# First attention layer: per-group maxima sent from ScalarE's queue, products turned ahead of the last maximum, later batches loaded behind the first group

## The chip, the core and the metric

The kernel runs on one core of a Trainium2 chip. The metric is the device time of one execution in microseconds, the median over several runs. A core has TensorE (PE; its weight loads are listed apart as PEld), VectorE (DVE), ScalarE (ACT), GpSimd (POOL) and SyncE (SP, which here only starts DMAs and waits). DMAs started by SP, by ACT and by POOL stand in three different queues (q1, q10 and q0 in the profile) and are carried by the same 16 DMA engines.

## What is computed

The reference is two layers over x of shape (4, 512, 256), each a cross attention and a feed forward block. Only the first attention, which the kernel calls layer 0's, is touched:

```python
xq = _layernorm(x, ln_w)                      # x is itself a layernorm's result
q = (xq @ Wq).reshape(B, S, H, D)             # H = 16 heads of D = 16
kv = (style_tokens @ Wkv).reshape(B, -1, 2, H, D)
k, v = (kv[:, :, 0], kv[:, :, 1])
scores = jnp.einsum('bshd,blhd->bhsl', q, k) / np.sqrt(D)
scores = jnp.where(kvm > 0, scores, NEG)
attn = jax.nn.softmax(scores, axis=-1)
out = jnp.einsum('bhsl,blhd->bshd', attn, v)
...
return out @ Wo
```

Behind it come a top-2-of-8 experts block, a banded attention with 16 heads of 64, and a gated feed forward block with quantised activations. Their code is the same before and after.

## The kernel before

All engines' programs are written out by hand and tied together by semaphores; each stage is a block, and the next begins when all engines have left it. The first stage is `attention_l0`. It treats the work as 16 groups: 4 batches times 4 groups of 4 heads, group i having buffer i % 4. For each group the scores are computed twice. The first time, 16 matmuls (`fill`, L474) write score tiles of 128 queries by 512 keys into one of three PSUM banks, and VectorE takes each tile's row maximum (`maximum`, L638). The maxima of a group are split into two float32r parts by GpSimd (`split_max`, L362), turned by VectorE (`turn_max`, L644), and sent to DRAM and fetched back as two extra rows of the query operand `qs` (`put_max`, L293 and L296). The second time, `s2` (L485) computes the transposed scores with the negative maximum already added by those rows, ScalarE takes the exponential (`exps`, L575), and `pv` (L494) multiplies by the values into the bank O_BANK. The fetched rows must be there for the first `s2` of a group.

Operands come the same way: queries and keys of a batch are projected, split into a high and a low part, stored to DRAM (`store`, L255: the queries from SP, the keys from GpSimd), and loaded per group in another layout (`load`, L284 and L285). A load is 8 DMAs: for `qs` and for `ks`, for each of two halves, one of 16 rows and one of 34 (`qs`) or 36 (`ks`) rows. `R_MAX` = 50 and `R_END` = 52, `DH0` = 16.

In the loop, iteration i does four steps c = 0..3. In step c TensorE does `fill(i+2, 4c)`, `s2` of the next step in two halves with a fill between them, `fill(i+2, 4c+2)`, `pv(i, c)`, then perhaps a projection or an output projection, and `fill(i+2, 4c+3)`. A fill may be written when the tile three items before has been read. So the first `s2` of group i+1 comes in step 3 of iteration i. VectorE takes the maxima in the same order and, in step 0 behind its first maximum, does `normalise(i-1)`: it turns the products of the last group out of O_BANK (L651, which frees the bank for `pv(i, 0)`), takes the reciprocal (L653), multiplies (L655) and turns again (L658). `turn_max(i+1)` follows the second maximum. SP's order at the end of iteration i is: the stores of a batch's queries if there are any, `load(i+4)` once `pv(i, 3)` is done, then `put_max(i+2)`. So the maxima wait on SP behind a load's issues and lie behind the load in its queue.

At the start ScalarE's queue brings wk, the first batch's context and wv; behind `high_q(0)` it starts the contexts of batches 1 to 3, the rest of the key mask and wo (L560 to L564). SP waits for the first batch's stores (L280) and loads groups 0 to 3. TensorE waits for the identity matrix (L498) ahead of its first matmul. The lines of `put_max` in the order in which SP goes through them:

```python
sp.wait_ge(maxT_ready, i + 1)
...
sp.dma_start(turned, mpartsT[:, n, :]).then_inc(max_out[n], 16)
sp.wait_ge(max_out[n], 16 * (i // NBUF + 1))
for h in HALVES:
    sp.dma_start(rows(qs[n], h, R_MAX, R_END).bitcast(F32), max_scr[n, 2 * h:2 * h + 2]).then_inc(max_in[n], 16)
```

Of the kernel before, what the change touches and what calls it, by code (L numbers as in the profile page):

```python
# [13 lines left out]
F32 = mybir.dt.float32  # L14
# [7 lines left out]
B, S, D = 4, 512, 256  # L22
# [154 lines left out]
def attention_l0(nc, psum, x_tok, ident, x_dram, xmask_dram, ctxT_dram, kvmask_dram, ln_w_dram, wq_dram, wk_dram, wv_dram, wo_dram,  # L177
# [16 lines left out]
    with ExitStack() as ctx:  # L194
# [57 lines left out]
        def store(engine, scr, order, b, m, done):  # L252

            for r, part in enumerate(order):
                engine.dma_start(scr[b, m * HEADS:(m + 1) * HEADS, r * DH0:(r + 1) * DH0], parts[part][:, m].bitcast(F32)).then_inc(done, 16)  # L255

        @block.sync
        def _(sp):
            sp.dma_start(x_tok[:, 0:TPB], x_dram[0].rearrange("(t p) d -> p t d", p=P)).then_inc(x_in, 16)
            sp.dma_start(kv_i[:, 0:S], kvmask_dram[0:S].partition_broadcast(P)).then_inc(kv_in, 16)  # L260
            sp.dma_start(xmask_i[:], xmask_dram).then_inc(kv_in, 16)
            sp.dma_start(lnw[:], ln_w_dram).then_inc(q_in, 16)
            sp.dma_start(wq[:], wq_dram.rearrange("(k p) n -> p k n", p=P)).then_inc(q_in, 16)
            for b in range(1, B):
                sp.dma_start(x_tok[:, b * TPB:(b + 1) * TPB], x_dram[b].rearrange("(t p) d -> p t d", p=P)).then_inc(x_in, 16)

            def store_q(b):
                for m in range(KC):
                    sp.wait_ge(q_lo_ready, b * KC + m + 1)
                    store(sp, q_scr, Q_ROWS, b, m, q_out)  # L270

            def load(i):
                n, (b, g) = i % NBUF, divmod(i, NG0)
                if i >= NBUF:
                    sp.wait_ge(pv_done, (i - NBUF + 1) * TPB)
                if i == NBUF:
                    sp.wait_ge(rows_out, 16 * (B + 2))
                if g == 0:
                    sp.wait_ge(k_out, STORED * (b + 1))
                    sp.wait_ge(q_out, STORED * (b + 1))  # L280
                for tile, scr, again, end in ((qs[n], q_scr, AGAIN["q"], R_MAX), (ks[n], k_scr, AGAIN["k"], R_END)):
                    heads = scr[b].rearrange("(g p h) r n -> g h r p n", p=NP, h=2)
                    for h in HALVES:
                        sp.dma_start(rows(tile, h, 0, DH0).bitcast(F32), heads[g, h, again * DH0:(again + 1) * DH0]).then_inc(loaded[n], 16)  # L284
                        sp.dma_start(rows(tile, h, DH0, end).bitcast(F32), heads[g, h, 0:end - DH0]).then_inc(loaded[n], 16)  # L285

            def put_max(i):
                n = i % NBUF
                sp.wait_ge(maxT_ready, i + 1)
                if i >= NBUF:  # L290
                    sp.wait_ge(max_in[n], (i // NBUF) * MAX_IN)
                turned = max_scr[n].rearrange("a j (t c q) -> c (a j t) q", c=4, q=32)
                sp.dma_start(turned, mpartsT[:, n, :]).then_inc(max_out[n], 16)  # L293
                sp.wait_ge(max_out[n], 16 * (i // NBUF + 1))
                for h in HALVES:
                    sp.dma_start(rows(qs[n], h, R_MAX, R_END).bitcast(F32), max_scr[n, 2 * h:2 * h + 2]).then_inc(max_in[n], 16)  # L296

            store_q(0)
            sp.wait_ge(rows_out, 16 * 3)
            for i in range(NBUF):  # L300
                load(i)
            put_max(0)
            store_q(1)
            put_max(1)
            for i in range(NGRP0):
                if i < 2 * NG0 and i % NG0 == 3:
                    store_q(2 + i // NG0)
                if i + NBUF < NGRP0:
                    load(i + NBUF)
                if i + 2 < NGRP0:  # L310
                    put_max(i + 2)

        @block.gpsimd
        def _(pool):
# [78 lines left out]
        def _(pe):  # L393
# [19 lines left out]

            def turn_h(b, k):
                ps = take(number["h", b, k])
                pe.wait_ge(hn_ready, b + 1)
                for t in range(TPB):
                    last = nc.tensor.transpose(ps[:, t * P:(t + 1) * P], hn[:, b * TPB + t, k * P:(k + 1) * P], ident[:])
                last.then_inc(item_psum, 1)
# [75 lines left out]
                                            probs[:, c % 2, j, :], start=c == 0, stop=c == TPB - 1)  # L495
                last.then_inc(pv_done, 1)

            pe.wait_ge(built, 2)  # L498
            pe.wait_ge(w_in, 32)
            for b in range(2):  # L500
                for phase in PHASES:
# [32 lines left out]
        def _(act):  # L534
# [22 lines left out]
            mask_value(0, S)  # L557
            high_k(0)
            high_q(0)
            act.dma_start(ctxT[:, 1], ctxT_dram[1].rearrange("(k p) n -> p k n", p=P)).then_inc(ctx_in[1], 16)  # L560
            act.dma_start(kv_i[:, S:], kvmask_dram[S:].partition_broadcast(P)).then_inc(kv_rest, 16)
            act.dma_start(wo[:], wo_dram).then_inc(wo_in, 16)
# [4 lines left out]
            high_k(1)  # L567
            high_q(1)

            def exps(i, c, p):  # L570
                step = i * TPB + c
                act.wait_ge(s2_psum, step * NP + p + 1)
                if p == 0 and step >= 2:
                    act.wait_ge(pv_done, step - 1)
                nc.scalar.activation(probs[:, c % 2, 2 * p:2 * p + 2], psum[:, S2_FIRST + 2 * p:S2_FIRST + 2 * p + 2], ACT.Exp).then_inc(probs_ready, 1)  # L575

            for i in range(NGRP0):
                for c in range(TPB):
                    exps(i, c, 0)
                    exps(i, c, 1)  # L580

        @block.vector
        def _(dve):
# [59 lines left out]
                dve.wait_ge(parts_ready, i + 1)  # L643
                v.transpose(mpartsT[:, i % NBUF], mparts[:, i % 2].bitcast(F32)).then_inc(maxT_ready, 1)  # L644

            def normalise(i):

                dve.wait_ge(pv_done, (i + 1) * TPB)
                if i:
                    dve.wait_ge(normalised, i)  # L650
                v.transpose(turned[:].rearrange("p c e -> p (c e)"), psum[:, O_BANK]).then_inc(o_read, 1)  # L651
                dve.wait_ge(o_read, i + 1)
                chain.step(v.reciprocal(inv[:], turned[:, :, DH0]))  # L653
                weight = inv[:].unsqueeze(2).to_broadcast([P, S // SLOT, DH0])
                chain.step(v.tensor_tensor(turned[:, :, 0:DH0], turned[:, :, 0:DH0], weight, ALU.mult))  # L655
                if i >= 2 * NG0:
                    dve.wait_ge(item_psum, read(number["y", i // NG0 - 2, 1]))
                v.transpose(attnT[:, i % (2 * NG0)], turned[:].rearrange("p c e -> p (c e)")).then_inc(normalised, 1)  # L658
# [28 lines left out]
            for i in range(NGRP0):  # L687
                for c in range(TPB):
                    maximum(i + 2, 4 * c)
                    if c == 0 and i:  # L690
                        normalise(i - 1)
                    maximum(i + 2, 4 * c + 1)
                    if c == 0:
                        turn_max(i + 1)
                    maximum(i + 2, 4 * c + 2)
                    if c % 2 == 0 and i < 2 * NG0:
                        keep(2 + i // NG0, PHASES[i % NG0], c // 2)
                    if c % 2 and i % NG0 == 3 and i > NG0:
                        add_output(i // NG0 - 1, c // 2)
                    maximum(i + 2, 4 * c + 3)  # L700
            normalise(NGRP0 - 1)
            for t in range(TPB):
                n = number["last", t]
                dve.wait_ge(item_psum, read(n))
# [1065 lines left out]
```

## Time and profile before

| what | us |
|---|---|
| median of 3 runs | 1693.77 (1691.42 to 1694.56) |
| the profiled execution's own time | 1701.34 |
| its span in the trace | 1699.5 |
| first stage in the trace: first block, until SP starts the next stage's loads | 0 to 378.8 |
| of this, ahead of the first score tile | 0 to 60.1 |
| of this, iterations 0 to 15 with their tail | 94 to 378 |

The profile shows one execution. Busy times are shares of the span: PE 73%, DVE 49%, ACT 34%, POOL 22%. These are averages over stages with different limits, so the argument is read from stretches of the first stage alone: its timeline, the waits in it, and the DMA queues in it. Times are microseconds from the span's start. In a timeline row the first number is the start, the second the duration of what was merged, "x" the count, and the bracket the idle time ahead of it with what ended it.

### The profile page before, as it was taken

The page shows a single profiled execution, that of the slowest core. Times are in us where ns is not written, and L with a number is a line of the kernel's source. Part 1 is how long each engine was busy: PE and PEld are TensorE (multiplying, and loading weights), DVE is VectorE, ACT ScalarE, POOL GpSimd, SP SyncE. Part 2 cuts the span into 40 slices and gives each one's busy share as a digit, 9 for nine tenths or more (in the row PEclk, how much of TensorE's full clock was granted, in tenths as well). Part 3 has the DMA queues.
Part 4 walks back from the last instruction along what each step waited for, and adds up shares of the span by engine and source line. Part 5 has one row for each costly group of instructions (what it writes and reads, how often), then busy time and mean ns, then how long its engine had stood idle before and what let it go on. Part 6 is the DMA issues. An engine that isn't in the chain of part 4 may idle for free. (4 is left out here: it accounts for less than half of the span.)

```text
span 1699.5 us, 21715 instructions
## 1 busy us (share of the span) xinstructions
PE 1247.8 (73%) x7490; PEld 924.2 (54%) x7490; DVE 826.9 (49%) x1547; ACT 584.1 (34%) x1266; POOL 377.6 (22%) x349
## 2 busy tenths in 40 slices
PE   3599898975099999971178888897888887493027
PEld 2233333444099999961156676675667666472016
DVE  6478677634011111107646636645663664536881
ACT  1035344431033233322144434434443442334340
POOL 3121010000600000007513403321340332002700
PEclk8689796795599999995599999999999999797559
DMA  6422223116455555525111111101111110000001
GB/s 190 123 85 82 71 81 102 58 41 199 167 187 183 186 187 184 184 74 200 41 38 38 38 26 32 43 14 37 38 38 26 35 41 1 0 0 0 0 1 50
DMA packets 63456, 132.62 MB, mean 78 GB/s; under 512 B 10912, under 2 KB 31520, under 8 KB 63232
## 3 DMA queue, kind: packets, MB, share of 16 engines
q1 hardware_dynamic: 52304, 103.75, 19.9%
q0 software_dynamic: 9136, 23.61, 4.5%
q10 hardware_dynamic: 1920, 3.93, 0.7%
q8 instruction: 66, 1.08, 0.3%
q14 instruction: 30, 0.25, 0.1%
HBM read 88.52 MB, written 25.95 MB: 67 GB/s over the span
## 5 line engine op out<-in xcount | busy, mean ns | idle before, releaser
L1212 POOL TENSOR_TENSOR pr<-pr,inv 128x512 f32<-128x512 f32 (+1 forms) x128 | 159.3, 1254 | 390.4 <-DVE inv L1406 390.3
L1343 ACT ACTIVATE pr<-psum,nmax 128x256 f32<-128x256 f32 (+1 forms) x256 | 133.1, 527 | 221.8 <-DVE nmax L1401 221.8
L638 DVE TENSOR_REDUCE nmax<-psum 128x1 f32<-128x512 f32 x256 | 159.9, 679 | 47.2 <-PE psum L474 47.1
L575 ACT ACTIVATE probs<-psum 128x1024 f32<-128x1024 f32 x128 | 124.6, 1022 | 155.0 <-PE psum L485 154.8
L990 ACT ACTIVATE hidT<-psum,b1T 128x128 f32<-128x128 f32 x312 | 89.4, 369 | 184.3 <-PE psum L954 184.2
L1257 PE MATMUL psum<-k_hilo,q_hilo 128*128 128x256 f32 (+1 forms) x256 | 105.6, 413 | 63.7 <-DVE k_hilo L1393 57.2
L954 PE MATMUL psum<-xT,w 128*128 128x128 f32 x1248 | 147.9, 277 | 0.0
L954 PEld LDWEIGHTS psum<-xT,w 128*128 128x128 f32 x1248 | 144.5, 194 | 0.3 <-DVE xT L1000 0.3
L965 PE MATMUL psum<-w_all,hidT 128*128 x624 | 141.0, 379 | 0.0
L474 PE MATMUL psum<-ks,qs 50*128 50x512 f32 x256 | 112.4, 578 | 36.6 <-DMA ks<-k_scr 27.8
L1401 DVE TENSOR_REDUCE nmax<-psum 128x2 f32<-128x512 f32 (+1 forms) x128 | 105.3, 823 | 68.5 <-PE psum L1260 66.8
L1007 DVE TENSOR_TENSOR y<-psum,b 128x256 f32<-128x256 f32 x39 | 16.6, 425 | 250.0 <-PE psum L965 250.0
L1426 DVE COPY prT<-psum 128x512 f32<-128x512 f32 (+1 forms) x128 | 103.8, 811 | 49.2 <-PE psum L1271 49.2
L965 PEld LDWEIGHTS psum<-w_all,hidT 128*128 128x128 f32 x624 | 115.7, 190 | 14.1
L1572 PE MATMUL psum<-wdT,gate 128*128 128x256 f32 x192 | 43.5, 391 | 101.6 <-ACT gate L1594 101.6
L474 PEld LDWEIGHTS psum<-ks,qs 50*128 50x128 f32 x256 | 46.3, 222 | 128.0 <-DVE nmax L638 72.1
L1282 PE MATMUL psum<-prT,v 128*64 128x128 f32 x1280 | 99.8, 286 | 0.2
L1271 PE MATMUL psum<-ident,pr 128*128 128x128 f32 x640 | 94.6, 280 | 6.8 <-DVE prT L1426 6.8
L1257 PEld LDWEIGHTS psum<-k_hilo,q_hilo 128*128 128x128 f32 x256 | 51.1, 200 | 84.3 <-issue 74.5
L1572 PEld LDWEIGHTS psum<-wdT,gate 128*128 128x128 f32 x192 | 37.7, 197 | 107.5 <-ACT gate L1594 102.1
L494 PE MATMUL psum<-probs,vaug 128*32 128x512 f32 x512 | 84.4, 738 | 10.3 <-DVE turned L651 9.5
L1271 PEld LDWEIGHTS psum<-ident,pr 128*128 128x128 f32 x640 | 78.6, 145 | 15.1 <-issue 8.4
(275 smaller groups left out, 2298.7 us busy)
## 6 DMA issues: line engine op xcount, KB each, us to landing
w<-in_w SPq DMA_DIRECT2D x39, 1024.0 KB, 5.0
q_lohi<-q_hilo SPq DMA_DIRECT2D x64, 256.0 KB, 3.7
w_all<-in_w SPq DMA_DIRECT2D x8, 1024.0 KB, 12.0
xs_scr<-zeros POOLq DMA_DIRECT2D x8, 624.0 KB, 6.8
xs<-xs_scr SPq DMA_DIRECT2D x39, 128.0 KB, 4.9
ys_scr<-y POOLq DMA_DIRECT2D x39, 128.0 KB, 2.0
ks<-k_scr SPq DMA_DIRECT2D x32, 144.0 KB
qs<-q_scr SPq DMA_DIRECT2D x32, 136.0 KB
```

Source lines behind the costliest of these rows:

```text
L474: nc.tensor.matmul(ps, rows(qs[n], h, 0, R_MAX)[:, p, t * P:(t + 1) * P], rows(ks[n], h, 0, R_MAX)[:, p, :], start=True, stop=True).then_i ...
L575: nc.scalar.activation(probs[:, c % 2, 2 * p:2 * p + 2], psum[:, S2_FIRST + 2 * p:S2_FIRST + 2 * p + 2], ACT.Exp).then_inc(probs_ready, 1)
L638: v.tensor_reduce(nmax[:, i % NBUF, at:at + 1], got("max", i, s), AX.X, ALU.max, negate=True).then_inc(item_read, 1)
L954: last = nc.tensor.matmul(ps_h[j % 2][:, m], w1_bufs[j % NB][:, k, m * P:(m + 1) * P], xT[:, j % 2, k], start=k == 0, stop=k == KC - 1)
L965: last = nc.tensor.matmul(ps_y[j % 2], hidT[:, j % 2, m], w, start=m == 0, stop=m == MH - 1)
L1212: nc.gpsimd.tensor_tensor(pr[:, qt, :, 0:w], pr[:, qt, :, 0:w], inv[:, qt].unsqueeze(2).to_broadcast([P, 2, w]), ALU.mult).then_inc(s["p_r ...
L1257: mm(out, xa[:, n, a, qt * P:(qt + 1) * P], ya[:, n, a, k0 * P:k0 * P + w], start=True, stop=False)
L1271: last = nc.tensor.transpose(psum[:, 4 + a, c * P:(c + 1) * P], pr[:, qt, a, c * P:(c + 1) * P], ident[:])
L1282: last = mm(psum[DH1 * a:DH1 * (a + 1), 6, qt * P:(qt + 1) * P], vv[:, k0 + c, p * P + a * DH1:p * P + (a + 1) * DH1], prT[:, u % 2, a, c ...
L1343: last = nc.scalar.activation(pr[:, qt, a, 0:w], psum[:, 2 * (u % 2) + a, 0:w], ACT.Exp, bias=nmax[:, qt, a:a + 1], accum_out=sums[:, qt, ...
L1401: v.tensor_reduce(nmax[:, qt], psum[:, 2 * (u % 2):2 * (u % 2) + 2, 0:w], AX.X, ALU.max, negate=True).then_inc(s["max_ready"], 1)
L1426: v.tensor_copy(prT[:, u % 2, :, 0:w], psum[:, 4:6, 0:w]).then_inc(s["t_read"], 1)
```

## The change

1. `put_max` is taken apart into `send_max` and `fetch_max` and moved from SP to ScalarE. The first pair stands ahead of all exponentials. Then `send_max(i+1)` stands behind both exponentials of step 0 of iteration i and `fetch_max(i+1)` behind both of step 1. Each waits where it stands: the send for the turned maxima, the fetch for the sent maxima to have landed.
2. `normalise` is taken apart. `turn_products(i)` turns the products in step 3 of iteration i, ahead of that step's last maximum, and waits there for `pv(i, 3)`. `divide_products(i-1)` stays in step 0 but moves behind `turn_max(i+1)`.
3. SP starts the queries' loads of groups 0 and 1, ScalarE the keys' loads of groups 0 and 1, and ScalarE waits for group 0 to have landed before it starts the contexts of batches 1 to 3, the rest of the mask and wo. From group 2 on SP starts both loads, with nothing of the maxima between them. The second batch's query stores come right behind the load of group 3.
4. TensorE's wait for the identity matrix moves from ahead of its first matmul to the first transpose.

```diff
@@ -254,6 +254,14 @@
             for r, part in enumerate(order):
                 engine.dma_start(scr[b, m * HEADS:(m + 1) * HEADS, r * DH0:(r + 1) * DH0], parts[part][:, m].bitcast(F32)).then_inc(done, 16)
 
+        def load(engine, i, tile, scr, again, end):
+
+            n, (b, g) = i % NBUF, divmod(i, NG0)
+            heads = scr[b].rearrange("(g p h) r n -> g h r p n", p=NP, h=2)
+            for h in HALVES:
+                engine.dma_start(rows(tile[n], h, 0, DH0).bitcast(F32), heads[g, h, again * DH0:(again + 1) * DH0]).then_inc(loaded[n], 16)
+                engine.dma_start(rows(tile[n], h, DH0, end).bitcast(F32), heads[g, h, 0:end - DH0]).then_inc(loaded[n], 16)
+
         @block.sync
         def _(sp):
             sp.dma_start(x_tok[:, 0:TPB], x_dram[0].rearrange("(t p) d -> p t d", p=P)).then_inc(x_in, 16)
@@ -269,46 +277,32 @@
                     sp.wait_ge(q_lo_ready, b * KC + m + 1)
                     store(sp, q_scr, Q_ROWS, b, m, q_out)
 
-            def load(i):
-                n, (b, g) = i % NBUF, divmod(i, NG0)
-                if i >= NBUF:
-                    sp.wait_ge(pv_done, (i - NBUF + 1) * TPB)
-                if i == NBUF:
-                    sp.wait_ge(rows_out, 16 * (B + 2))
-                if g == 0:
-                    sp.wait_ge(k_out, STORED * (b + 1))
-                    sp.wait_ge(q_out, STORED * (b + 1))
-                for tile, scr, again, end in ((qs[n], q_scr, AGAIN["q"], R_MAX), (ks[n], k_scr, AGAIN["k"], R_END)):
-                    heads = scr[b].rearrange("(g p h) r n -> g h r p n", p=NP, h=2)
-                    for h in HALVES:
-                        sp.dma_start(rows(tile, h, 0, DH0).bitcast(F32), heads[g, h, again * DH0:(again + 1) * DH0]).then_inc(loaded[n], 16)
-                        sp.dma_start(rows(tile, h, DH0, end).bitcast(F32), heads[g, h, 0:end - DH0]).then_inc(loaded[n], 16)
-
-            def put_max(i):
-                n = i % NBUF
-                sp.wait_ge(maxT_ready, i + 1)
-                if i >= NBUF:
-                    sp.wait_ge(max_in[n], (i // NBUF) * MAX_IN)
-                turned = max_scr[n].rearrange("a j (t c q) -> c (a j t) q", c=4, q=32)
-                sp.dma_start(turned, mpartsT[:, n, :]).then_inc(max_out[n], 16)
-                sp.wait_ge(max_out[n], 16 * (i // NBUF + 1))
-                for h in HALVES:
-                    sp.dma_start(rows(qs[n], h, R_MAX, R_END).bitcast(F32), max_scr[n, 2 * h:2 * h + 2]).then_inc(max_in[n], 16)
+            def load_q(i):
+                if i % NG0 == 0:
+                    sp.wait_ge(q_out, STORED * (i // NG0 + 1))
+                load(sp, i, qs, q_scr, AGAIN["q"], R_MAX)
+
+            def load_k(i):
+                if i % NG0 == 0:
+                    sp.wait_ge(k_out, STORED * (i // NG0 + 1))
+                load(sp, i, ks, k_scr, AGAIN["k"], R_END)
 
             store_q(0)
             sp.wait_ge(rows_out, 16 * 3)
-            for i in range(NBUF):
-                load(i)
-            put_max(0)
+            sp.wait_ge(k_out, STORED)
+            load_q(0)
+            load_q(1)
+            for i in range(2, NBUF):
+                load_q(i)
+                load_k(i)
             store_q(1)
-            put_max(1)
-            for i in range(NGRP0):
+            sp.wait_ge(rows_out, 16 * (B + 2))
+            for i in range(NGRP0 - NBUF):
                 if i < 2 * NG0 and i % NG0 == 3:
                     store_q(2 + i // NG0)
-                if i + NBUF < NGRP0:
-                    load(i + NBUF)
-                if i + 2 < NGRP0:
-                    put_max(i + 2)
+                sp.wait_ge(pv_done, (i + 1) * TPB)
+                load_q(i + NBUF)
+                load_k(i + NBUF)
 
         @block.gpsimd
         def _(pool):
@@ -413,6 +407,8 @@
 
             def turn_h(b, k):
                 ps = take(number["h", b, k])
+                if b == 0 and k == 0:
+                    pe.wait_ge(built, 2)
                 pe.wait_ge(hn_ready, b + 1)
                 for t in range(TPB):
                     last = nc.tensor.transpose(ps[:, t * P:(t + 1) * P], hn[:, b * TPB + t, k * P:(k + 1) * P], ident[:])
@@ -495,7 +491,6 @@
                                             probs[:, c % 2, j, :], start=c == 0, stop=c == TPB - 1)
                 last.then_inc(pv_done, 1)
 
-            pe.wait_ge(built, 2)
             pe.wait_ge(w_in, 32)
             for b in range(2):
                 for phase in PHASES:
@@ -557,6 +552,11 @@
             mask_value(0, S)
             high_k(0)
             high_q(0)
+            act.wait_ge(k_out, STORED)
+            act.wait_ge(rows_out, 16 * 3)
+            for i in range(2):
+                load(act, i, ks, k_scr, AGAIN["k"], R_END)
+            act.wait_ge(loaded[0], LOADS)
             act.dma_start(ctxT[:, 1], ctxT_dram[1].rearrange("(k p) n -> p k n", p=P)).then_inc(ctx_in[1], 16)
             act.dma_start(kv_i[:, S:], kvmask_dram[S:].partition_broadcast(P)).then_inc(kv_rest, 16)
             act.dma_start(wo[:], wo_dram).then_inc(wo_in, 16)
@@ -567,6 +567,22 @@
             high_k(1)
             high_q(1)
 
+            def send_max(i):
+
+                n = i % NBUF
+                act.wait_ge(maxT_ready, i + 1)
+                if i >= NBUF:
+                    act.wait_ge(max_in[n], (i // NBUF) * MAX_IN)
+                turned = max_scr[n].rearrange("a j (t c q) -> c (a j t) q", c=4, q=32)
+                act.dma_start(turned, mpartsT[:, n, :]).then_inc(max_out[n], 16)
+
+            def fetch_max(i):
+
+                n = i % NBUF
+                act.wait_ge(max_out[n], 16 * (i // NBUF + 1))
+                for h in HALVES:
+                    act.dma_start(rows(qs[n], h, R_MAX, R_END).bitcast(F32), max_scr[n, 2 * h:2 * h + 2]).then_inc(max_in[n], 16)
+
             def exps(i, c, p):
                 step = i * TPB + c
                 act.wait_ge(s2_psum, step * NP + p + 1)
@@ -574,10 +590,16 @@
                     act.wait_ge(pv_done, step - 1)
                 nc.scalar.activation(probs[:, c % 2, 2 * p:2 * p + 2], psum[:, S2_FIRST + 2 * p:S2_FIRST + 2 * p + 2], ACT.Exp).then_inc(probs_ready, 1)
 
+            send_max(0)
+            fetch_max(0)
             for i in range(NGRP0):
                 for c in range(TPB):
                     exps(i, c, 0)
                     exps(i, c, 1)
+                    if c == 0 and i + 1 < NGRP0:
+                        send_max(i + 1)
+                    if c == 1 and i + 1 < NGRP0:
+                        fetch_max(i + 1)
 
         @block.vector
         def _(dve):
@@ -643,12 +665,14 @@
                 dve.wait_ge(parts_ready, i + 1)
                 v.transpose(mpartsT[:, i % NBUF], mparts[:, i % 2].bitcast(F32)).then_inc(maxT_ready, 1)
 
-            def normalise(i):
+            def turn_products(i):
 
                 dve.wait_ge(pv_done, (i + 1) * TPB)
                 if i:
                     dve.wait_ge(normalised, i)
                 v.transpose(turned[:].rearrange("p c e -> p (c e)"), psum[:, O_BANK]).then_inc(o_read, 1)
+
+            def divide_products(i):
                 dve.wait_ge(o_read, i + 1)
                 chain.step(v.reciprocal(inv[:], turned[:, :, DH0]))
                 weight = inv[:].unsqueeze(2).to_broadcast([P, S // SLOT, DH0])
@@ -687,18 +711,20 @@
             for i in range(NGRP0):
                 for c in range(TPB):
                     maximum(i + 2, 4 * c)
-                    if c == 0 and i:
-                        normalise(i - 1)
                     maximum(i + 2, 4 * c + 1)
                     if c == 0:
                         turn_max(i + 1)
+                        if i:
+                            divide_products(i - 1)
                     maximum(i + 2, 4 * c + 2)
                     if c % 2 == 0 and i < 2 * NG0:
                         keep(2 + i // NG0, PHASES[i % NG0], c // 2)
                     if c % 2 and i % NG0 == 3 and i > NG0:
                         add_output(i // NG0 - 1, c // 2)
+                    if c == TPB - 1:
+                        turn_products(i)
                     maximum(i + 2, 4 * c + 3)
-            normalise(NGRP0 - 1)
+            divide_products(NGRP0 - 1)
             for t in range(TPB):
                 n = number["last", t]
                 dve.wait_ge(item_psum, read(n))
```

## Rows read from the trace of the kernel before

**Rows 1.** Windows: stretch, its length, busy us by engine, PEclk, DMA share, GB/s

```profile
47.00:61.00 14.00, 0.92 (x3) 0.50 (x3) 0.29 (x2) 0.00 (x0) 0.00 (x0) 0.50 0.41 116
168.00:186.00 18.00, 13.54 (x61) 4.98 (x54) 10.53 (x20) 6.04 (x7) 5.09 (x9) 0.73 0.39 108
```

**Rows 2.** Timeline of the start, from the first batch's query stores to the first maxima

```profile
33.31 0.74 SPq L255 DMA_DIRECT2D q_scr<-q_lo  x1
...
48.53 0.35 SPq L284 DMA_DIRECT2D qs<-q_scr  x1
...
60.08 1.22 PE L474 MATMUL psum<-ks,qs 50*128 50x512 f32 x3 [27.81 <-DMA ks<-k_scr]
60.91 9.66 DVE L638 TENSOR_REDUCE nmax<-psum 128x1 f32<-128x512 f32 x16 [13.71 <-PE psum L474]
```

**Rows 3.** DMA queue view, 41 to 42 us: queue, packets, MB, share of 16 engines

```profile
q10 hardware_dynamic: 160, 0.31, 79.3%
q1 hardware_dynamic: 56, 0.10, 26.1%
```

**Rows 4.** Timeline of SP and DMA queue view 98 to 99 us: the second batch's query stores

```profile
90.67 0.59 SPq L255 DMA_DIRECT2D q_scr<-q_lo  x1
...
q1 hardware_dynamic: 40, 0.07, 17.2%
```

**Rows 5.** Waits: SP's own, 0 to 380 us, then PE's, 0 to 720 us

```profile
SPq L296 <- DMA max_scr<-mpartsT: 86.0, 16, 9.7
...
PE psum L485 <- DMA qs<-max_scr: 12.8, 7, 4.0
PE psum L494 <- DVE turned L651: 9.5, 14, 0.9
```

**Rows 6.** Timeline of iteration 2, which begins at 128.63

```profile
128.63 0.50 PE L474 MATMUL psum<-ks,qs 50*128 50x512 f32 x2
129.16 1.29 DVE L638 TENSOR_REDUCE nmax<-psum 128x1 f32<-128x512 f32 x2 [0.22 <-PE psum L474]
130.37 0.71 DVE L651 STREAM_TRANSPOSE turned<-psum 128x512 f32<-128x512 f32 x1
132.49 0.65 DVE L638 TENSOR_REDUCE nmax<-psum 128x1 f32<-128x512 f32 x1
133.28 0.54 SPq L293 DMA_DIRECT2D max_scr<-mpartsT  x1
134.66 1.94 ACT L575 ACTIVATE probs<-psum 128x1024 f32<-128x1024 f32 x2 [3.32 <-PE psum L485]
139.40 0.53 SPq L296 DMA_DIRECT2D qs<-max_scr  x2
139.57 1.06 PE L494 MATMUL psum<-probs,vaug 128*32 128x512 f32 x8
```

**Rows 7.** Timeline of PE: iteration 1's start and its third products

```profile
112.83 0.50 PE L474 MATMUL psum<-ks,qs 50*128 50x512 f32 x2
122.83 1.06 PE L494 MATMUL psum<-probs,vaug 128*32 128x512 f32 x8
```

**Rows 8.** Timeline of SP: maxima sent and fetched with no load in flight

```profile
332.73 0.53 SPq L293 DMA_DIRECT2D max_scr<-mpartsT  x1
334.66 0.53 SPq L296 DMA_DIRECT2D qs<-max_scr  x2
346.60 0.52 SPq L293 DMA_DIRECT2D max_scr<-mpartsT  x1
351.00 0.53 SPq L296 DMA_DIRECT2D qs<-max_scr  x2
```

**Rows 9.** DMA queue view, 349 to 350 us, then the DMA share, 136 to 140 us

```profile
q0 software_dynamic: 71, 0.33, 99.1%
q1 hardware_dynamic: 17, 0.00, 1.4%
...
DMA  1111111111111111111111210111000000000000
```

## The prediction

> **What bounds the kernel now.** Layer 1 and the experts are untouched and start when the first stage ends, so only that stage is read. I read the windows first. From 47 to 61 us no engine works, VectorE last to stop, at a DMA share of 0.41 [rows 1]. The timeline says why: the first batch's query stores start at 33.31, group 0's load only at 48.53, the first score tile at 60.08, and VectorE idles 13.71 us ahead of its maxima [rows 2]. The queue view shows what held the stores up: from 41 to 42 us ScalarE's queue (contexts, mask, wo) moves 160 packets, SP's 56 [rows 3]. The second batch's stores, started alone at 90.67, are done by 98.4, 7.7 us on [rows 4]. In the loop SP waits 86.0 us for sent maxima, but what that costs TensorE is 12.8 us in 7 waits, 2.9 of them in the tail, and freeing the products' bank costs it 9.5 [rows 5]. Everything below is counted from T, an iteration's begin (128.63 for iteration 2).
>
> **The start.** Part 3 lets the stores run without the 2.8 MB behind them: 33.31 + 7.7 = 41.0. The keys' loads of two groups (0.85 MB) now run beside them; at 0.31 MB in a us [rows 3] that is 2.7 us, in which the stores get between all and half of their rate, so 0 to 1.4 us; I take 42.5. Then only group 0's queries are missing. The whole load took 60.08 - 48.53 = 11.5 us [rows 2]; half its bytes would take 5.8. The load ends in a long stretch with a DMA share near 0.1 [rows 9], one or two engines of 16, and the 34-row query transfers have no even spread over 16, so I take 9 of the 5.8 to 11.5: first tile at 51.5, not 60.08, 8.6 us sooner. It can't gain over 13.7, as VectorE's layernorm covers the rest [rows 2]. Next late: batch 1's context and the rest of the mask, started at 51.5 and wanted 9.7 us later, behind VectorE's 9.66 us of maxima [rows 2]. That is 0 to 2 us late; I take 0. Group 0's maxima are sent while the second batch's stores and the last loads are in flight, in exchange for no such company before; 0 to 3 us, I take 1.5. **Start: -7 us (-4 to -13).** Part 4 gives nothing: VectorE reads the first tile only after its layernorm, whatever TensorE has written by then. If VectorE came first, the cover would be gone, but it doesn't.
>
> **The turned products.** In step 0 VectorE now does the rest of `normalise` behind `turn_max`. Its work is the same: 2.1 us from the turn at 130.37 to the next maximum at 132.49 [rows 6], 0.71 of it moved into step 3, where it has 0.22 us of idle time to fill [rows 6]. `turn_products` waits for `pv(i, 3)` with the last maximum behind it, but that maximum's tile comes later on TensorE anyway. So where VectorE is the limit, 0 to -0.2. TensorE's wait for the bank (0.73 per group, 9.5 in all [rows 5]) goes, but its next fill waits for the third maximum, which comes no sooner. It is worth something only where a long projection follows `pv(i, 0)` or the clock is low. **-3 us (0 to -9).**
>
> **The maxima on ScalarE.** ScalarE goes through its program in order, so behind a waiting send or fetch stand all later exponentials, and TensorE waits for those: `s2` overwrites the banks that they read, `pv` needs their results. The send first. It was started at T + 4.65 (133.28); without the 2.1 us ahead of it and with the last maximum 0.5 later it comes at T + 3.1. Step 1's exponentials, possible before, now start behind it, at T + 3.6, and the first ends at T + 4.6. The `s2` that wants it stands on TensorE behind a fill that waits for VectorE's maximum of 132.49, so until T + 4.5 [rows 6]: covered.
>
> The fetch is the question. Behind step 1's exponentials it waits until the send has landed, at D, and step 2's exponentials, which began at T + 6.0 (134.66), begin at D + 0.5 [rows 6]. Their two halves take 1.0 us each (1.94 for both [rows 6]), and `pv(i, 2)` follows, so at D + 3.0. It began at T + 10.0 in iteration 1 [rows 7] and T + 10.9 in iteration 2, where the clock was low [rows 6].
>
> How long does a send take? Alone 1.9 us; beside GpSimd's zero fills 4.4 [rows 8]; behind a load in SP's own queue 6.1 [rows 6]. In its own queue it still shares engines with a load that runs from T to T + 9 or so. From 349 to 350 us both are there: GpSimd's queue moves 71 packets of 4.6 KB, the maxima 17 of their 128 [rows 9]. The packets of a load have 1.9 KB [rows 3]; if turns are taken packet by packet, the maxima get 17 x 4.6 / 1.9 = 41 in a us, and all 128 take 3.1. Send time 1.9 + 3.1 = 5.0, D = T + 8.1, and `pv(i, 2)` at T + 11.1. That is 1.1 us late in iterations like 1 (1, 3, 4), 0.2 in 2 and 6, nothing in 5 (low clock), and nothing in 7 and 11, where 3.7 us of output projection stand in between: 3.7. In 8 to 10 the zero fills share too, which I price at 1 us more each, and their `pv` stood at T + 10 to 11: some 1.5 each, 4.5. Iteration 0 has no load, 12 an early one, 13 none: 0. Together +8 us. Against it TensorE's waits on fetched maxima outside the tail go, 12.8 - 2.9 = 9.9 [rows 5]: the fetch is now started at D, and is wanted at D + 4. In the tail (iteration 14) there are no maxima to cover anything: step 1's exponentials wait for `turn_max(15)` 1 to 2.4 us and step 2's for the send beside the zero fills, against a fetch that starts a little sooner: +1.5 (-1.4 to +2.5).
>
> The granted clock: where TensorE stood for 4 us on a fetch, it fell, 0.73 in that window [rows 1]. That wait goes, but many stalls of 1 us come; I put +2 us (0 to +10) on it.
>
> The Trainium skill (DMA: Bandwidth & Descriptors, Issuing engines are not separate DMA queues) says that DMAs of the scalar, sync and gpsimd engines run on the same 16 DMA engines and interleave, so that another issuer saves only issue time. By it the maxima would gain nothing from their new queue beyond that; this is the second rival. The rows speak against a full delay, since the 17 packets moved beside a queue at 99.1% [rows 9].
>
> **Sum.** -7 - 3 + 8 - 9.9 + 1.5 + 2 = -8.4; I round to -8 for the two bounded guesses. The profiled execution's 1701.3 becomes 1693.3. It lies 7.6 above the median of 1693.77, so the forecast is 1693.8 - 8 = **1686 us**.
>
> **Rivals.** *Sends pass the load.* From 41 to 42 us ScalarE's queue got three packets to SP's one [rows 3]. If the maxima are favoured so, a send takes 2 to 3 us, D = T + 5.6, and no exponential is late: -7 - 3 - 9.9 + 1 = -19, **1675 us**. Against it: 4.4 us beside the zero fills [rows 8].
>
> *ScalarE stands for the whole load* (slower). If the send lands only with the load, as in SP's queue, D = T + 10.8 [rows 6], and `pv(i, 2)` at T + 13.8: 3.8 late in 1, 3 and 4, 2.9 in 2 and 6, 4 to 6 in 8 to 10 where sends took 7 to 8 us: about 33, and with the low clock +2. -7 + 33 - 9.9 + 1.5 + 2 = +20, **1714 us**. It turns slower than before once D passes about T + 8.9, that is a send of 5.8 us. For it: 86.0 us of waiting for sends is the largest wait of SP [rows 5], and it would now stand on an engine whose results are wanted.
>
> *The start gives nothing.* If the stores were slow by themselves or the loads beside the contexts are, only +8 - 9.9 - 3 + 1.5 + 2 = -1 is left: **1692 us**. Against it: 7.7 us alone [rows 4].
>
> **Chances.** The forecast's case 0.38 (its own range 1680 to 1695), passing sends 0.20, the standing ScalarE in whole or part 0.30, no gain at the start 0.12. A measurement of this kernel can tell about 0.2%, 3.4 us, from no change. Faster by more: most of the first case (0.28) and all of the second, 0.48. Within: 0.09 of the first, 0.08 of the last, 0.04 of the third, 0.21. Slower: 0.01, 0.26 and 0.04, 0.31. The range holds 8 in 10: 1672 to 1712.
>
> **What would show it.** First tile at 51.5: start right; at 60, wrong. The idle time ahead of the exponentials of step 2: 0 if sends pass, about 3 us if they take turns, above 5 if ScalarE stands for the load. The waits of `s2` on `max_scr` near 0 in all cases outside the tail. The wait of `pv` for the turned products gone, with TensorE's weight loads waiting for maxima instead. Wrong altogether if the clock in iterations 1 to 6 falls below 0.8.

## The result and the profile after

The changed kernel is slower: 1747.83 us, median of 4 runs (1745.18 to 1751.63), against 1694.16 for the kernel before, a ratio of 1.032 (95% interval 1.030 to 1.034). The span of its profiled execution is 1746.3 us, 46.8 more than before. Nearly all of that, 46.1, lies in the first stage: SP starts the next stage's loads at 424.9 instead of 378.8.

The waits of the first stage (engine, line, what it waited for: us in total, times, longest):

```profile
DVE nmax L660 <- PE psum L470: 76.1, 44, 7.6
ACT probs L591 <- DMA max_scr<-mpartsT: 75.3, 13, 7.4
...
PE psum L470 <- DMA qs<-q_scr: 21.7, 1, 21.7
...
PE psum L481 <- ACT probs L591: 51.4, 24, 6.2
...
PE psum L481 <- DMA qs<-max_scr: 5.9, 1, 5.9
```

ScalarE's exponentials (L591) wait 75.3 us for sent maxima to land, 13 times, and TensorE's second scores (L481) wait 51.4 us for exponentials. Before, SP had that first wait and TensorE waited 12.8 us for fetched maxima [rows 5]. That wait of TensorE has shrunk to 5.9 us, one time, at the very first group. The wait of the products for the turn, 9.5 before [rows 5], is down to 0.2.

One iteration, iteration 2 (its begin T is 138.51; the matching rows of before are [rows 6]), from the timeline of PE, ACT and its queue:

```profile
138.51 0.50 PE L470 MATMUL psum<-ks,qs 50*128 50x512 f32 x2
...
141.36 0.53 ACTq L577 DMA_DIRECT2D max_scr<-mpartsT  x1
142.00 1.94 ACT L591 ACTIVATE probs<-psum 128x1024 f32<-128x1024 f32 x2 [3.64 <-PE psum L490]
149.06 0.53 ACTq L584 DMA_DIRECT2D qs<-max_scr  x2
149.69 3.85 ACT L591 ACTIVATE probs<-psum 128x1024 f32<-128x1024 f32 x4 [5.76 <-DMA max_scr<-mpartsT]
150.77 0.79 PE L481 MATMUL psum<-qs,ks 52*128 52x512 f32 x2 [3.71 <-ACT probs L591]
...
152.84 1.94 PE L490 MATMUL psum<-probs,vaug 128*32 128x512 f32 x8
```

The send starts at T + 2.9. The fetch starts at T + 10.6, as soon as the send has landed, and four exponentials follow without a gap, those of steps 2 and 3. Step 2's could have started at 144.7, when TensorE had written their scores. TensorE stands 3.71 us for them. What it does next runs slower too: the products take 1.94 us, where they take 1.06 at full clock [rows 7]. Step 1's exponentials, at 142.00, start behind the send as well.

The same stretch in the DMA queue view, packets, MB, share of 16 engines. First ScalarE's queue (q10) in the microseconds from 143 and from 144 us, then the load's queue (q1) and ScalarE's in those from 145, 146 and 147:

```profile
q10 hardware_dynamic: 25, 0.00, 2.0%
...
q10 hardware_dynamic: 41, 0.01, 3.3%
...
q1 hardware_dynamic: 24, 0.05, 13.1%
q10 hardware_dynamic: 4, 0.00, 0.3%
...
q1 hardware_dynamic: 22, 0.05, 11.6%
q10 hardware_dynamic: 22, 0.00, 1.8%
...
q1 hardware_dynamic: 26, 0.05, 11.8%
q10 hardware_dynamic: 26, 0.00, 2.1%
```

Up to 145 us the send moves 66 packets. In the microsecond from 145 the load is down to two engines (a share of 0.131 is 2.1 of 16), and only 4 packets of the send go, though it was started over three before. From 146 us on the two queues move packet for packet. What was left for these two engines, 66 packets up to 149 us, is half of the send. Spread over all 16 engines the send would have left them an eighth, so it ran on about four (an estimate from these counts).

### The profile page after: what moved, and what is told of

Same layout as the page of the kernel before. It is cut to its first block and busy times, and to the rows that moved or that the text cites. A ratio compares the mean times of both kernels' runs of the same rounds, so it can differ in the third digit from the quotient of the medians.

```text
span 1746.3 us, 21715 instructions
## 1 busy us (share of the span) xinstructions
PE 1263.4 (72%) x7490; PEld 926.4 (53%) x7490; DVE 826.9 (47%) x1547; ACT 582.0 (33%) x1266; POOL 376.8 (22%) x349
## 5 line engine op out<-in xcount | busy, mean ns | idle before, releaser
L591 ACT ACTIVATE probs<-psum 128x1024 f32<-128x1024 f32 x128 | 123.5, 1022 | 206.2 <-DMA max_scr<-mpartsT 75.3
L470 PE MATMUL psum<-ks,qs 50*128 50x512 f32 x256 | 107.2, 553 | 32.9 <-DMA qs<-q_scr 21.7
L481 PE MATMUL psum<-qs,ks 52*128 52x512 f32 x256 | 74.2, 520 | 57.8 <-ACT probs L591 51.4
L470 PEld LDWEIGHTS psum<-ks,qs 50*128 50x128 f32 x256 | 45.0, 219 | 115.2 <-DVE nmax L660 60.1
```

What stands on the lines that cost most here:

```text
L470: nc.tensor.matmul(ps, rows(qs[n], h, 0, R_MAX)[:, p, t * P:(t + 1) * P], rows(ks[n], h, 0, R_MAX)[:, p, :], start=True, stop=True).then_i ...
```

## The experiments

The ratios are to the kernel before on the same chip, with their intervals. That kernel's median was 1694.2 to 1697.1 us on the chips used, so a difference between rows of different groups (the changed kernel; e1 to e4; e5 to e8; e9 to e12) is good to some 3 us. "Next stage" is the moment at which SP starts the next stage's loads in the profiled execution, 378.8 before and 424.9 in the changed kernel.

| kernel | us | ratio (95%) | next stage |
|---|---|---|---|
| changed kernel | 1747.8 | 1.032 (1.030 to 1.034) | 424.9 |
| e1: the change, maxima on SP | 1690.7 | 0.996 (0.994 to 0.998) | 367.9 |
| e2: before, maxima on ScalarE | 1759.8 | 1.037 (1.034 to 1.040) | 438.4 |
| e3: before, products turned ahead | 1693.3 | 0.998 (0.996 to 0.999) | 372.9 |
| e4: before, new order of the loads | 1694.2 | 0.998 (0.997 to 1.000) | 372.5 |
| e5: the change, fetch one step later | 1693.7 | 0.997 (0.995 to 0.999) | 378.1 |
| e6: the change, fetch on SP | 1687.6 | 0.995 (0.993 to 0.997) | 365.6 |
| e7: the change, loads spread | 1684.7 | 0.993 (0.990 to 0.996) | 363.4 |
| e12: the change, queries' loads spread | 1687.4 | 0.993 (0.990 to 0.995) | 368.7 |
| e8: before, loads spread | 1677.5 | 0.988 (0.984 to 0.992) | 358.6 |
| e11: e5, loads spread | 1664.1 | 0.982 (0.979 to 0.984) | 343.9 |
| e10: e6, loads spread | 1662.5 | 0.979 (0.977 to 0.981) | 346.4 |
| e9: e1, loads spread | 1657.7 | 0.976 (0.975 to 0.978) | 340.2 |

### The parts one by one

**e1, the maxima back on SP.** Theory A is that ScalarE, standing behind the fetch for the landing of the send, costs the time; the rivals are the turned products and the new start.

```diff
-            send_max(0)
-            fetch_max(0)
...
-                    if c == 0 and i + 1 < NGRP0:
-                        send_max(i + 1)
-                    if c == 1 and i + 1 < NGRP0:
-                        fetch_max(i + 1)
...
+                if i + 2 < NGRP0:
+                    put_max(i + 2)
```

> The changed kernel with the maxima sent and fetched on SyncE again, in the old order. Theory A (ScalarE stands behind the fetch until the send has landed, and the send lands with the load): the loss of 54 us is gone and the start's gain shows, 1683 to 1692 us, with no exponential waiting for max_scr. Rival B (turning the products in step 3, which holds the last maximum back, costs the time): still above 1720. Rival C (the new order of the start delays everything behind it): 1700 to 1720.

1690.7 us: the whole loss is gone, and the other three parts together are a gain of 0.4%. The exponentials have no wait for `max_scr` left. TensorE has one, for the fetched rows:

```profile
PE psum L497 <- DMA qs<-max_scr: 28.6, 11, 4.6
```

It is more than twice the 12.8 us of before [rows 5]. The other parts shorten the iterations, and the maxima's way through DRAM became no shorter: SP's waits for sends to land are 107.2 us in all, against 86.0 before.

**e2, only the maxima moved.** The kernel before, with `put_max` taken out of SP and the same `send_max` and `fetch_max` on ScalarE as in the change.

```diff
-                if i + 2 < NGRP0:
-                    put_max(i + 2)
...
+                    if c == 0 and i + 1 < NGRP0:
+                        send_max(i + 1)
+                    if c == 1 and i + 1 < NGRP0:
+                        fetch_max(i + 1)
```

> The kernel before with the maxima alone moved to ScalarE. Theory A: nearly the whole loss, 1735 to 1750 us, with 70 us or more of exponentials waiting for max_scr. The maxima are turned 2 us later than in the changed kernel, but the load starts at the same point, so the send lands with it all the same. Rival B or C: within 10 us of before.

1759.8 us, above what was expected, and 12 above the changed kernel. The wait for `max_scr` was expected at 70 us or more and is 61.8; a second wait was not expected at all:

```profile
ACT probs L576 <- DVE mpartsT L651: 86.5, 15, 9.5
...
ACT probs L576 <- DMA max_scr<-mpartsT: 61.8, 13, 6.4
PE psum L470 <- ACT probs L576: 43.8, 31, 5.3
```

Beside the wait for the landing ScalarE waits 86.5 us at the send for the turned maxima, which here still stand behind the whole of `normalise` on VectorE. Not all of this second wait is felt by TensorE (43.8 us for exponentials in all). In the changed kernel, with VectorE's new order, 4.8 us of it are left in this view. So part 1 needs part 2; but with both, part 1 still turns 1690.7 (e1) into 1747.8.

**e3, only the products.** VectorE's program is that of the change, all else that of before.

```diff
                 for c in range(TPB):
                     maximum(i + 2, 4 * c)
-                    if c == 0 and i:
-                        normalise(i - 1)
                     maximum(i + 2, 4 * c + 1)
                     if c == 0:
                         turn_max(i + 1)
+                        if i:
+                            divide_products(i - 1)
...
+                    if c == TPB - 1:
+                        turn_products(i)
                     maximum(i + 2, 4 * c + 3)
```

> The kernel before with the turned products alone. Theory A and the prediction's step: 0 to 9 us faster, 1685 to 1694, the wait of the product matmuls for the turn gone. Rival B: 20 us or more slower.

1693.3 us, a gain of 0.2% that the interval just separates from none. The wait of the products for the turn is gone from TensorE's list, and this stands in its place:

```profile
PE psum L485 <- DMA qs<-max_scr: 21.8, 9, 4.7
```

9.5 us of waits taken away, 9.0 more of the next one (12.8 before, [rows 5]). Where the rest of the small gain comes from is not shown.

**e4, only the loads' order.** Part 3 alone, `put_max` on SP.

```diff
+            load_q(0)
+            load_q(1)
+            for i in range(2, NBUF):
+                load_q(i)
+                load_k(i)
...
+            for i in range(2):
+                load(act, i, ks, k_scr, AGAIN["k"], R_END)
+            act.wait_ge(loaded[0], LOADS)
             act.dma_start(ctxT[:, 1], ctxT_dram[1].rearrange("(k p) n -> p k n", p=P)).then_inc(ctx_in[1], 16)
```

> The kernel before with the new order of the loads alone, the maxima on SyncE. The prediction's step: first score tile 5 to 9 us sooner, and 4 to 8 us of it left at the end, 1686 to 1690. In the changed kernel the tile came 4.9 us sooner and all of it was lost again by the second group. If that was the send of group 0 from ScalarE, it is kept here; if it was the later contexts and loads, it is lost here too (1692 to 1696).

1694.2 us; the first score tile comes at 53.5 instead of 60.1, 6.6 us sooner. Only 2.0 us of it are left at the first turn of the products (112.57 against 114.57 before), with a wait for the fetched rows of group 0 of 4.1 us between:

```profile
PE psum L495 <- DMA qs<-max_scr: 19.4, 10, 4.1
```

So most of the start's gain is lost at the first fetch whichever engine sends, the second case of the expectation. Group 0's maxima are turned at 81.20, 6.0 us sooner than before. But SP still stands at the issues of group 3's load and starts the send only at 84.56, and with the loads in flight it takes 5.9 us; before it took 2.7, from 87.44. The fetch starts at 90.44, against 90.09 before. The second batch's stores play no part here: SP starts them at 91.01, behind the fetch.

### Which wait, and how long

**e5, the fetch one step later.**

```diff
-                    if c == 1 and i + 1 < NGRP0:
+                    if c == 2 and i + 1 < NGRP0:
                         fetch_max(i + 1)
```

> The changed kernel with the fetch on ScalarE behind step 2's exponentials instead of step 1's. Theory A: the send lands some 10 us behind the iteration's begin whatever stands before it, so ScalarE then waits some 1 to 3 us instead of 6, and of the 54 us some 15 are left: 1700 to 1715. If a wait anywhere on ScalarE were as dear as this one: 1740 or more.

1693.7 us, better than the range. One digit takes away 54 us of the 57 between e1 and the change.

```profile
PE psum L481 <- DMA qs<-max_scr: 21.2, 8, 5.5
...
ACT probs L591 <- DMA max_scr<-mpartsT: 25.3, 6, 5.5
PE psum L481 <- ACT probs L591: 8.5, 14, 1.4
```

ScalarE still waits 25.3 us for the landing, but TensorE now waits only 8.5 for exponentials, not 51.4. Its wait for fetched rows has risen from 5.9 to 21.2, as the fetch starts later.

**e6, the fetch on SP, the send on ScalarE.**

```diff
-                    if c == 1 and i + 1 < NGRP0:
-                        fetch_max(i + 1)
...
+                if i + 2 < NGRP0:
+                    fetch_max(i + 2)
```

> The changed kernel with only the fetch given back to SyncE; ScalarE still sends. Theory A: it is the wait for the landing that costs, not the wait for the turned maxima nor the send's issue, so 1685 to 1695, like the kernel with both on SyncE. If the send's own wait (ScalarE stands until the maxima are turned) costs too, 5 to 15 us above that.

1687.6 us, level with e1 within both intervals.

```profile
PE psum L493 <- DMA qs<-max_scr: 18.2, 9, 3.7
...
PE psum L493 <- ACT probs L596: 8.9, 13, 2.0
```

The send on ScalarE, with its own wait for the turned maxima, makes TensorE wait 8.9 us for exponentials (0.5 in e1), and that is made up by 10.4 us less for fetched rows (28.6 in e1). What cost the 57 us is the wait for the landing ahead of the fetch.

### Why a send takes as long as a load

**e7 and e8, the loads spread.** Each transfer of 34 or 36 rows is cut into one of 32 and one of the rest; the same is done to the changed kernel (e7) and to the one before (e8).

```diff
-    LOADS = 16 * 2 * 2 * 2
+    LOADS = 16 * 2 * 2 * 3
...
-                engine.dma_start(rows(tile[n], h, DH0, end).bitcast(F32), heads[g, h, 0:end - DH0]).then_inc(loaded[n], 16)
+                engine.dma_start(rows(tile[n], h, DH0, 3 * DH0).bitcast(F32), heads[g, h, 0:2 * DH0]).then_inc(loaded[n], 16)
+                engine.dma_start(rows(tile[n], h, 3 * DH0, end).bitcast(F32), heads[g, h, 2 * DH0:end - DH0]).then_inc(loaded[n], 16)
```

> The changed kernel, maxima on ScalarE, with each 34-row (36-row) transfer of a load split into one of 32 rows and one of the rest. Theory A2: the sends are slow because the 34-row transfers run on two DMA engines, which the sends need too; with 32 rows on all 16 the load is over in some 5 us, a send takes 2 to 4 us and the loss is gone: 1675 to 1695. Rival: sends are slow beside any traffic of that many bytes: 1730 to 1750 as before.

> The kernel before with the same split of the loads. Theory A2: SyncE's sends take 3 to 4 us instead of 6 to 8, TensorE's 12.8 us of waits for fetched maxima go, and the first score tile comes some 4 us sooner: 1672 to 1685. Rival: more and smaller transfers change nothing or cost issue time: 1690 to 1700.

e7: 1684.7 us. The same bytes, four more transfers per load, and 63 us less, with `send_max` and `fetch_max` where the change put them. e7's timeline in iteration 2 (SP's first load at 124.41), then its waits:

```profile
127.14 0.53 ACTq L578 DMA_DIRECT2D max_scr<-mpartsT  x1
...
130.08 0.54 ACTq L585 DMA_DIRECT2D qs<-max_scr  x2
...
ACT probs L592 <- DMA max_scr<-mpartsT: 17.1, 8, 2.8
PE psum L482 <- ACT probs L592: 18.3, 24, 2.0
```

The send lands in 2.9 us instead of 7.7 (141.36 to 149.06 above); in iterations 1 to 8 it takes 2.5 to 5.1. e8: 1677.5 us, 1.2% faster than before. TensorE's 12.8 us of waits for fetched rows are 3.0, and the first score tile comes at 55.8, 4.3 us sooner.

**e12, only the queries' transfers spread.**

```diff
-    LOADS = 16 * 2 * 2 * 2
+    LOADS = 16 * 2 * (3 + 2)
...
+                for first, last in (((DH0, 3 * DH0), (3 * DH0, end)) if end == R_MAX else ((DH0, end),)):
+                    engine.dma_start(rows(tile[n], h, first, last).bitcast(F32), heads[g, h, first - DH0:last - DH0]).then_inc(loaded[n], 16)
```

> The changed kernel with only the queries' 34-row transfers split, the keys' 36-row ones left. If it is the two engines of the 34-row transfers that make a send as long as the load, nearly the whole gain of the split is here: 1684 to 1692. If the number or size of the transfers mattered, about half of it: 1705 to 1725.

1687.4 us, nearly the whole gain of e7, with one transfer more for each half of the queries and none for the keys. So it is the queries' 34-row transfers that made the long stretch at a DMA share near 0.1 [rows 9], which held the sends back. The Trainium skill (DMA: Bandwidth & Descriptors, Why a DMA increments its semaphore by 16 and not by 1) says that a DMA runs on the largest number of engines up to 16 that divides the slowest dimension of both its sides. Worked out by that rule, as an estimate, it is 2 engines for 34 rows, 12 for 36 and 16 for 32. The trace agrees for the first: a share of 0.131 in the stretch shown above is 2.1 of 16 engines. No run counts the engines of the 36-row transfers alone, but cutting them too (e7) brings no more than e12 within both intervals.

### The best version

**e9, e10, e11.** The spread loads with the maxima on SP (e9), with the fetch on SP and the send on ScalarE (e10), and with both on ScalarE and the fetch behind step 2 (e11). The edits are those of e1, e6 and e5 together with that of e7.

> The changed kernel with both sends and fetches on SyncE and the even split of the loads: the gains of the parts on their own were 6 us (maxima on SyncE, parts 2 to 4) and 19 us (split). If they add, 1671; if the start's gain is partly the same (the split alone brought the first tile from 60 to 56), 1673 to 1680.

> The changed kernel with only the fetch on SyncE and the even split. With the unsplit loads this was 3 us faster than both on SyncE, within the uncertainty. If a send on ScalarE passes the load in flight, 1670 to 1676; if the queue makes no difference once the load is short, the same as the run with both on SyncE within 3 us.

> The changed kernel with the split and the fetch on ScalarE behind step 2's exponentials. The split alone left 17 us of exponentials waiting for the landing; one step later the send has landed, so that wait is near 0: 1672 to 1680, against 1685 with the fetch behind step 1.

All three came out below what was expected. The best is e9, 1657.7 us, 2.4% faster than before. In it TensorE's waits for fetched rows are

```profile
PE psum L498 <- DMA qs<-max_scr: 4.0, 3, 2.6
```

against 28.6 us in e1, and the products' wait for the turn is gone. Parts 2 to 4 bring 6 us on the old loads (e1) and 20 us on the spread ones (e9 against e8). On the old loads they brought 15.8 us more of waits for fetched rows with them (28.6 in e1, 12.8 before), on the spread ones 1.0 (4.0 in e9, 3.0 in e8), so most of their gain had been hidden there. Part of it is the start's: the first turn of the products comes 9.0 us sooner in e9 than in e8 (102.4 against 111.3), but 1.9 sooner in e1 than before. e10 and e11 are behind e9 by 5 and 6 us. In both, step 1's exponentials still stand behind the send, which waits for the turned maxima, and TensorE waits 10.4 and 10.3 us for exponentials, against 1.0 in e9. On the spread loads no shorter wait for fetched rows makes up for that.

## Why the prediction was wrong, point by point

**The failed step** is the send time in "The maxima on ScalarE": "Send time 1.9 + 3.1 = 5.0, D = T + 8.1". Measured D was T + 10.6 in iteration 2, a send of 7.7 us, and 7.5 to 9.3 us in iterations 1 to 11. The turns packet for packet, on which the 3.1 rested, are right: 26 against 26 in a microsecond. That they took about 3 us is luck, though: the prediction had all 128 packets at 41 in a us, and it was 66 of them, on two engines, at 22 to 26. What was missing is a late start. Those packets began to move only after 145.5 us, over four after the issue. The rival "ScalarE stands for the whole load" had D = T + 10.8, which is within 0.2 of what happened, and by the prediction's own sign (above 5 us of idle time ahead of step 2's exponentials) it is this rival: 5.76. It was given 0.30 in whole or part, and the row that would have favoured it was there: the sends in SP's queue took 6 to 8 us.

**The price of that D** was too small as well, in the rival too: 1714, not 1748. (The rival's sum leaves out the -3 for the turned products; with it, it is 1710.) The next table gives the length of each iteration, from turn to turn of the products (L651 before, L673 after):

```
iteration   1    2    3    4    5    6    7    8    9   10   11   12   13
before   15.8 15.5 15.9 21.2 18.6 15.4 23.9 15.6 18.5 17.1 22.1 15.6 14.5
after    22.8 20.3 21.7 23.2 23.4 20.0 23.9 19.7 20.7 20.6 23.8 16.4 15.2
```

The sum is 42 us longer; the rival had 33 - 9.9 + 2 = 25. Iteration 7 is as argued (0). Iterations 11 to 13, put at 0, are 1.7, 0.8 and 0.7 longer. Iteration 5 was put at 0 and is 4.8. Iteration 1, put at 3.8 in the rival, is 7.0: TensorE's wait was 4.18, and then the clock was down. Its rows, from the timeline of PE:

```profile
122.52 1.07 PE L490 MATMUL psum<-probs,vaug 128*32 128x512 f32 x8
...
128.19 0.51 PE L481 MATMUL psum<-qs,ks 52*128 52x512 f32 x2 [4.18 <-ACT probs L591]
...
130.26 1.93 PE L490 MATMUL psum<-probs,vaug 128*32 128x512 f32 x8
132.12 3.58 PE L405 MATMUL psum<-wv,ctxT 128*128 128x256 f32 x8
```

The same products took 1.07 us ahead of the wait and 1.93 behind it. The projection took 3.58, against 1.99 in iteration 1 before. That is 2.5 us for these two groups of instructions alone. The granted clock from 130 to 132 us was 0.50, the lower level. The prediction allowed 2 us for the clock in all iterations together. Over iterations 1 to 6 it was 0.92 before and 0.82 in the changed kernel, just above the 0.8 that the prediction named as its sign. The same holds for the whole price: from e1 to the changed kernel TensorE's waits for exponentials and for fetched rows grow by 28 us (29.1 to 57.3), the time by 57, and the granted clock from 100 to 370 us falls from 0.92 to 0.82.

**The start** (-7, range -4 to -13) came out at +1.4 by the first turn (115.95 against 114.57). Its steps: the stores, put at 42.5, had landed at 46.1. They were started 1.2 us later than before (34.52) and took 11.6 us, against the 7.7 that the prediction took for stores alone. The keys' loads beside them, put at 2.7 us, did not end after that: ScalarE's queue still moved 83 packets from 44 to 46 us. The load of the queries was put at 9 us and took 9.0 (46.1 to 55.2). The first tile was put at 51.5 and came at 55.2. The term for group 0's maxima was sized wrong: their send took 7.9 us and TensorE stood 5.9 for the rows, put at 1.5. The clause "the second batch's stores and the last loads are in flight" names the cause. In e4 the loads alone, with SP as sender, make TensorE wait 4.1.

**Turned products** (-3, range 0 to -9): right in sign and in the size of the part alone (e3, 0.2%, some 4 us). That the gain would pass into the next wait, TensorE's for the fetched rows, was not said. The argument went only as far as the next fill.

**The waits for fetched rows** (-9.9): they went, as forecast. The single one left is that of group 0.

**The send ahead of step 1** "covered": right in iterations 1 to 7, wrong from 8 to 13. There TensorE waits for the exponentials that stand behind the send, 1.06 or 1.07 us each time, 6.4 us in all. It falls on iterations 12 and 13 too, which were put at 0. e10, where the send is all that ScalarE has of the maxima, has these waits too (10.4 us with the tail). Without part 2 the send is covered even less (86.5 us of waits in e2). The tail, put at +1.5, is +2.8 (from the last turn listed to the next stage, 34.5 before and 37.3 after).

**The forecast's sign** hung on one duration, with the zero at a send of 5.8 us by the prediction's own reckoning. It took 7.5 to 9.3 in iterations 1 to 11.

## What to carry to other kernels

A wait for a DMA's landing belongs on an engine whose later instructions nobody wants soon, or so late in its program that the transfer has landed. The same sends and fetches took 57 us more from ScalarE than from SyncE, and with the fetch one step later only 3 more. When a small transfer takes as long as the big one in flight, look at the DMA share of the stretch: near 2 of 16 engines meant here that the big one was badly cut, and 32 rows plus the rest in place of 34 and 36 was worth 19 us (e8), more than the three reorderings without it (6 us, e1). A part that gains little alone may be hidden behind the next wait: the same three parts brought 6 us before that wait was removed and 20 after. And a stall of TensorE can cost more than its own length, as what follows it ran here at the lower clock.

## What the runs showed of the hardware

The queues of SyncE and ScalarE take turns packet by packet on the engines that both want (22 and 22, 26 and 26 in a microsecond), though one queue's packets are of about 2 KB and the other's far smaller: 0.05 MB against under 0.01. But the later queue's first packets there came over four microseconds after the issue, while on engines that the load no longer held they moved from 143.5 us on, some 2 after it. Why is open: no run told apart whether the issue or the engine holds them back. The two engines of the load carried 11 to 13 packets of 2 KB per microsecond each. After a wait of TensorE of about 4 us its products took 1.93 instead of 1.07 us, at a granted clock of 0.50: the lower of the two levels, 1.2 and 2.4 GHz.
